# Reordering the prologue of a transformer layer: weights, constants, q/k split, stores and exactness test ahead of batch 0

**Trace summary.** One profiled execution on the slowest core, in us unless ns is written; L12 is line 12 of the kernel. 1 busy time (PEld: TensorE's weight loads), 2 busy tenths in 40 slices (PEclk: granted clock), 3 DMA queues, 4 the chain that ended last, 5 costly groups with the idle time before them and its releaser, 6 DMA issues.

```text
span 1218.8 us, 18416 instructions
## 1 busy us (share of the span) xinstructions
PE 1167.4 (96%) x7335; PEld 807.9 (66%) x7335; DVE 772.8 (63%) x1138; ACT 505.9 (42%) x676; POOL 562.9 (46%) x505
## 2 busy tenths in 40 slices
PE   5579999999999999999999999999999999999997
PEld 3244677757775677856777477765778567775886
DVE  3927666477646776477774776567764777738513
ACT  5257511664127621385115741176313852156311
POOL 4238522465225642376224752256422663246433
PEclk8559999999999999999999999999999999999999
DMA  8961421413244222243214232341322431232000
GB/s 290 326 175 37 140 70 42 121 50 128 64 89 105 87 88 72 54 106 139 70 37 115 60 124 70 89 106 70 104 72 54 106 137 54 55 71 72 1 1 18
DMA packets 44892, 111.72 MB, mean 92 GB/s; under 512 B 8000, under 2 KB 19648, under 8 KB 44736
## 3 DMA queue, kind: packets, MB, share of 16 engines
q1 hardware_dynamic: 40624, 98.68, 28.5%
q10 hardware_dynamic: 4176, 11.80, 2.9%
HBM read 88.95 MB, written 21.50 MB: 91 GB/s over the span
## 4 chain that ended last, share of the span: by engine, by line
PE 86%; DMA 4%; POOL 3%; issue 3%; DVE 3%; SPq 1%; ACT 0%; POOLq 0%; ACTq 0%; DVEq 0%
PE PS L1114 53%; PE PS L1031 9%; PE PS L1000 6%; PE PS L1050 5%; PE PS L945 4%; PE PS L1057 3%; PE PS L962 2%; PE PS L1063 2%; DVE neg_max L728 2%; POOL diag_probs L503 2%; DMA max_rows_d<-max_rows 1%; DMA s_b<-s_dram 1%; DMA x_tok<-x_dram 1%; POOL rstd L516 1%; PE PS L1079 1%
## 5 line engine op out<-in xcount | busy, mean ns | idle before, releaser
L720 DVE TENSOR_REDUCE neg_max<-PS 128x3 f32<-128x1536 f32 x168 | 257.5, 1575 | 65.6 <-PE PS L1000 65.6
L629 ACT ACTIVATE probsT<-PS 128x1024 f32<-128x1024 f32 x256 | 248.0, 1021 | 84.7 <-PE PS L1031 84.7
L490 POOL TENSOR_TENSOR hidA_lo<-hidA_full,hidA_hi 128x512 fp32r<-128x512 f32 x128 | 174.0, 1360 | 231.9 <-DVE hidA_hi L912 186.8
L1114 PE MATMUL PS<-hidA_hi,g 128*128 128x512 f32 x512 | 205.6, 402 | 0.4 <-POOL hidA_lo L490 0.4
L1114 PE MATMUL PS<-hidC_hi,g 128*128 128x512 f32 x512 | 203.9, 398 | 0.0
L1114 PE MATMUL PS<-hidA_lo,g 128*128 128x512 f32 x512 | 200.0, 391 | 0.0
L1114 PE MATMUL PS<-hidC_lo,g 128*128 128x512 f32 x512 | 199.8, 390 | 0.0
L503 POOL TENSOR_TENSOR diag_probs<-probsT,mask 128x512 f32<-128x512 f32 x120 | 157.0, 1313 | 61.3 <-PE PS L1114 31.1
L490 POOL TENSOR_TENSOR hidC_lo<-hidC_full,hidC_hi 128x512 fp32r<-128x512 f32 x64 | 82.3, 1287 | 198.9 <-DVE hidC_hi L912 198.9
L1031 PE MATMUL PS<-stacks 66*128 66x512 f32 x512 | 154.7, 424 | 7.1 <-DMA stacks<-max_rows_d 6.9
L652 ACT ACTIVATE hidC_full<-PS,scales 128x512 f32<-128x512 f32 x64 | 44.2, 690 | 240.0 <-PE PS L1114 240.0
(11 more groups left out here) (120 smaller groups left out, 1606.4 us busy)
## 6 DMA issues: line engine op xcount, KB each, us to landing
stacks<-qk_rows SPq DMA_DIRECT2D x124, 256.0 KB
stacks<-qk_rows SPq DMA_DIRECT2D x248, 128.0 KB
qk_rows<-qk_hi SPq DMA_DIRECT2D x16, 512.0 KB, 2.6
qk_rows<-qk_lo SPq DMA_DIRECT2D x16, 512.0 KB, 3.4
xT_sb<-xT_dram SPq DMA_DIRECT2D x8, 512.0 KB, 4.2
g_raw<-h1T_dram ACTq DMA_DIRECT2D x4, 1024.0 KB, 13.3
g_raw<-h2T_dram ACTq DMA_DIRECT2D x4, 1024.0 KB, 17.8
x_tok<-x_dram SPq DMA_DIRECT2D x8, 512.0 KB, 5.3
```

The lines of the kernel that those rows point to most:

```text
L490: nc.gpsimd.tensor_tensor(lo[:, m, :], full[:, m, :], hi[:, m, :], ALU.subtract).then_inc(lo_done, 1)
L629: nc.scalar.activation(PT[:, s % RING, 2 * pair:2 * pair + 2, :], PS[:, 2 * pair:2 * pair + 2, :], ACT.Exp, scale=SCALE).then_inc(exp_done, 1)
L720: nc.vector.tensor_reduce(NEGM[:, group // 2, at + lo:at + hi], PS[:, 3 * side:3 * side + hi - lo, :], AX.X, ALU.max, negate=True).then_in ...
L1114: ins = nc.tensor.matmul(out, d if swapped else w, w if swapped else d, start=(k == 0 and part == 0), stop=(k == kts - 1 and part == 1))
```

**Old kernel.**

- time, median of 3 (lowest to highest): 1218.53 us (1216.33 to 1222.75)
- profiled execution: its own time, span in the trace: 1220.53 us, 1218.8 us
- busy over the span: PE, DVE, POOL, ACT: 96%, 63%, 46%, 42%
- PE busy, 20 to 30 us and 30 to 80 us: 0.64 of 10 us, 29.28 of 50 us
- granted clock of PE, 20 to 80 us, and from 100 us on: 0.50, 1.00
- share of the 16 DMA engines, 30 to 70 us: 0.96 to 1.04
- first attention exponential, first feed-forward matmul: 74.25 us, 133.30 us

**Reference program.**

```python
q, k, v = x @ Wq.T + bq, x @ Wk.T + bk, x @ Wv.T + bv      # 16 heads of 16
p = softmax(q @ k.T / sqrt(512)) * triu(ones)              # per head
x = layernorm(x + layernorm_gamma_beta(x + p @ v))
h = silu(tlin(x, w1)) * tlin(x, w2)                        # 256 -> 1024, tlin = (x @ w.T) * s
h = gelu(tlin(h, h1)); h = gelu(tlin(h, h2))               # 1024 -> 1024
x = layernorm(x + tlin(h, w3))                             # 1024 -> 256
```

**Change tried.**

- Two pairs of weights instead of three are loaded at the very start; the third goes behind the landing of the first stack with the others (the gate in `sum_lost`'s loop is at piece 2·EARLY − 1, now 3).
- The loads of the identity, the scales, gamma, beta and s3 move from SyncE's queue at the start to ScalarE's queue behind its part of the loads of the first stack. The bias of v keeps its place, with a semaphore of its own. TensorE waits for the constants at unit 8, VectorE and ScalarE ahead of attention 0.
- For batch 0, ScalarE writes only the high part of q and k, and VectorE makes the low part straight from PSUM; before, ScalarE wrote a full copy and GpSimd subtracted.
- The stores of q and k have a semaphore each (`q_stored`, `k_stored`) and are issued in the order q high, q low, k high, k low; the q rows of the first stack are loaded when q is stored, the k rows when k is stored, half of them by ScalarE's queue.
- The store of the first half of the maxima and its load come ahead of the loads of the transposed stack 1.
- The last four pieces are tested (a maximum of the low halves) and rounded by VectorE at the start of its attention 0. The flag is formed at step 8 instead of 14, and TensorE loads it inside the last projections.
- The warm-up of TensorE is 2 products of 512 columns instead of 9 of 128.

```diff
-EARLY = 3
+EARLY = 2
-WARM_UP = 9
+LATE = 4
+WARM_UP = 2
...
@@ sync
-            sp.dma_start(SC[:], ...).then_inc(consts_in, 16)
-            sp.dma_start(BV[:], ...).then_inc(consts_in, 16)
-            sp.dma_start(ID[:], ident).then_inc(consts_in, 16)
-            for t, src in ((GAM, gamma), (BET, beta), (S3, s3)):
-                sp.dma_start(t[:], ...).then_inc(consts_in, 16)
+            sp.dma_start(BV[:], ...).then_inc(bv_in, 16)
...
-            store_rows(0)
-            for g in range(2):
-                load_stacks(0, g, False)
+            for a in range(2):
+                sp.wait_ge(qk_biased, (a + 1) * DT)
+                store_part(a, 0, QKhi_f)
+                sp.wait_ge(qk_split, (a + 1) * DT)
+                store_part(a, 1, QKlo_f)
+            sp.wait_ge(q_stored, 2 * 16)
+            for r1 in range(2):
+                load_q_rows(sp, first_stack, 0, r1, stack_in[0])
+            sp.wait_ge(k_stored, 2 * 16)
+            load_k_rows(sp, first_stack, 0, 0, stack_in[0])
+            load_stacks(0, 1, False)
             for g in range(2, NQUAD):
                 load_rows(lambda rows: RST_f[rows, g - 2, :, :], g, first_rows_in[g - 2])
             load_stacks(0, 0, True)
-            load_stacks(0, 1, True)
             store_max(0, 0)
             load_max(0, 0)
+            load_stacks(0, 1, True)
             load_max(0, 1)
...
@@ gpsimd
-                    if first and s in ROUND_AT:
-                        round_piece(BEFORE + ROUND_AT.index(s))
...
-            split_qk(0, range(2 * DT))
...
@@ scalar
-                    if first and s in TEST_AT:
-                        sum_lost(BEFORE + TEST_AT.index(s))
...
-            bias_qk(0, range(2 * DT))
+            for n in range(2 * DT):
+                act.wait_ge(qk_proj, n + 1)
+                nc.scalar.activation(QKhi[:, n, :], PS[:, bank_qk(n), :], ACT.Identity,
+                                     bias=BQK[:, n:n + 1]).then_inc(qk_biased, 1)
             for n in range(2 * DT):
                 square_qk(0, n)
-            act.wait_ge(consts_in, 16 * N_CONSTS)
+            act.wait_ge(k_stored, 2 * 16)
+            load_k_rows(act, first_stack, 0, 1, stack_in[0])
+            act.dma_start(ID[:], ident).then_inc(consts_in, 16)
+            act.dma_start(SC[:], ...).then_inc(consts_in, 16)
+            for t, src in ((GAM, gamma), (BET, beta), (S3, s3)):
+                act.dma_start(t[:], ...).then_inc(consts_in, 16)
             for n in range(BEFORE):
                 sum_lost(n)
                 if n == 2 * EARLY - 1:
...
+            act.wait_ge(consts_in, 16 * N_CONSTS)
             per_batch(body)
...
@@ vector
+            def test_late(n):
+                dve.wait_ge(pair_in[(BEFORE + n) // 2], 16)
+                nc.vector.tensor_reduce(LOST[:, BEFORE + n:BEFORE + n + 1], halves[:, :, 0], AX.X,
+                                        ALU.max).then_inc(late_summed, 1)
+            def round_late(n):
+                dve.wait_ge(late_summed, n + 1)
+                nc.vector.tensor_copy(w[...], raw[...]).then_inc(late_rounded, 1)
+            def split_first(n):
+                dve.wait_ge(qk_biased, n + 1)
+                nc.vector.scalar_tensor_tensor(out=QKlo[:, n, :], in0=PS[:, bank_qk(n), :], scalar=BQK[:, n:n + 1],
+                                               in1=QKhi_f[:, n, :], op0=ALU.add, op1=ALU.subtract).then_inc(qk_split, 1)
...
+                if first:
+                    for n in range(LATE):
+                        test_late(n)
+                    for n in range(LATE):
+                        round_late(n)
+                    dve.wait_ge(lost_summed, BEFORE)
+                    dve.wait_ge(late_summed, LATE)
+                    nc.vector.tensor_reduce(LOST1[:], ...).then_inc(lost_row_summed, 1)
                 for g in range(NQUAD):
                     if first and g == 2:
-                        dve.wait_ge(lost_summed, len(PIECES))
-                        nc.vector.tensor_reduce(LOST1[:], ...).then_inc(lost_row_summed, 1)
-                    if first and g == 3:
                         dve.wait_ge(lost_all_summed, 1)
...
-            dve.wait_ge(consts_in, 16 * N_CONSTS)
+            dve.wait_ge(bqk_in, 16)
+            for n in range(2 * DT):
+                split_first(n)
+            dve.wait_ge(bv_in, 16)
             dve.wait_ge(consts_set, 5)
             take_v(0)
...
@@ tensor
-                    if b == 0 and s == STEPS - 2:
+                    if b == 0 and s == STEPS // 2:
                         pe.wait_ge(lost_row_summed, 1)
...
                     if b == 0:
                         pe.wait_ge(flag_set, 1)
+                        inexact = pe.value_load(FLAG[0:1, 0:1], min_val=0, max_val=1)
                     project_half(b + 1, 1, 0)
```

More of the change, by code:

```diff
@@ L29 @@
 PIECE = 1024
-EARLY = 3
+EARLY = 2
 AHEAD = 3
-TEST_AT = (1, 3, 5, 7)
-ROUND_AT = (3, 5, 7, 9)
-WARM_UP = 9
+LATE = 4
+WARM_UP = 2
 SCALE = 1.0 / float(S) ** 0.5
@@ L112, in build_program @@
     JUNK = place("low_halves", [P, 2, PIECE], BF16, C + 16 * KB)
-    JUNK_LATE = place("low_halves_late", [P, 2, PIECE], BF16, A + 8 * KB)
     RST, RST_f = both("first_stacks", [P, 2, QUAD, S], A + 8 * KB)
@@ L163, in build_program @@
         consts_in, q_w_in, k_w_in = sem("consts_in"), sem("q_w_in"), sem("k_w_in")
-        v_w_in, bqk_in = sem("v_w_in"), sem("bqk_in")
+        v_w_in, bqk_in, bv_in = sem("v_w_in"), sem("bqk_in"), sem("bv_in")
         pair_in = [sem(f"pair_in{n}") for n in range(11)]
@@ L169, in build_program @@
         chunk_in = [sem("chunk_in0"), sem("chunk_in1")]
-        rows_stored, max_stored, out_stored = sem("rows_stored"), sem("max_stored"), sem("out_stored")
+        q_stored, k_stored = sem("q_stored"), sem("k_stored")
+        max_stored, out_stored = sem("max_stored"), sem("out_stored")
         consts_set, masks_set = sem("consts_set"), sem("masks_set")
@@ L174, in build_program @@
         lost_row_summed, lost_all_summed = sem("lost_row_summed"), sem("lost_all_summed")
+        late_summed, late_rounded = sem("late_summed"), sem("late_rounded")
         flag_set = sem("flag_set")
@@ L289, in build_program, with first_stack, load_q_rows, load_k_rows @@
                   for i in range(raw.shape[1])]
-        BEFORE = len(PIECES) - len(TEST_AT)
-        N_CONSTS = 6
+        BEFORE = len(PIECES) - LATE
+        N_CONSTS = 5
+        def first_stack(rows):
+            return ST_f[rows, 0, 0, :, :]
+        def load_q_rows(engine, stack, group, r1, landed):
+            engine.dma_start(stack(slice(r1, P, 2))[:, 0:2, :].rearrange("m pair s -> m (pair s)"),
+                             qk_rows[0, group].rearrange("side d part e -> (side d part) e")).then_inc(landed, 16)
+        def load_k_rows(engine, stack, group, r1, landed):
+            for r2 in range(2):
+                engine.dma_start(stack(slice(2 * r1 + r2, P, 4))[:, 2:4, :].rearrange("m pair s -> m (pair s)"),
+                                 qk_rows[1, group, :, :, r2, :].rearrange("side d e -> (side d) e")).then_inc(landed, 16)
         @block.sync
@@ L298, in _ @@
             sp.dma_start(WV[:], wvT.rearrange("(t p) m -> p t m", p=P)).then_inc(v_w_in, 16)
-            sp.dma_start(SC[:], scales.rearrange("p (n t) -> p n t", n=4)).then_inc(consts_in, 16)
-            sp.dma_start(BV[:], bv.rearrange("(a d) -> a d", a=1).to_broadcast([P, D])).then_inc(consts_in, 16)
-            sp.dma_start(ID[:], ident).then_inc(consts_in, 16)
-            for t, src in ((GAM, gamma), (BET, beta), (S3, s3)):
-                sp.dma_start(t[:], src.rearrange("(a d) -> a d", a=1).to_broadcast([P, D])).then_inc(consts_in, 16)
+            sp.dma_start(BV[:], bv.rearrange("(a d) -> a d", a=1).to_broadcast([P, D])).then_inc(bv_in, 16)
             def load_rows(stack, group, landed):
                 for r1 in range(2):
[L308 to L312, removed]
+                    load_q_rows(sp, stack, group, r1, landed)
+                    load_k_rows(sp, stack, group, r1, landed)
             def load_stacks(b, group, transposed):
@@ L327, in load_stacks @@
                 if group == 0 and not transposed:
-                    after(sp, rows_stored, b, 4 * 16, 4 * 16)
+                    after(sp, q_stored, b, 2 * 16, 2 * 16)
+                    after(sp, k_stored, b, 2 * 16, 2 * 16)
                 if not transposed:
@@ L357, in store_rows, with store_part @@
                         after(sp, done, b, 2 * DT, (a + 1) * DT)
-                        sp.dma_start(qk_rows[a].rearrange("g side d part (pair s) -> part (g side d) pair s", pair=2)[part],
-                                     values[:, a * DT:(a + 1) * DT, :]).then_inc(rows_stored, 16)
+                        store_part(a, part, values)
+            def store_part(a, part, values):
+                sp.dma_start(qk_rows[a].rearrange("g side d part (pair s) -> part (g side d) pair s", pair=2)[part],
```

(57 more changed lines are left out.)

**After the run.** New time over old: 0.9903, so faster.

The changed kernel takes 1207.44 us (median of 4, 1205.02 to 1210.83) against 1219.86 us before (median of 4): ratio 0.9903, 95% interval 0.9879 to 0.9927. It is faster, by about 12 us. The profiled execution spans 1206.6 us instead of 1218.8 us, and the time comes out of the first 134 us: the first feed-forward product of batch 0 stands at 122.04 us instead of 133.30 us, 11.26 us of the 12.2.

A forecast was written before the change was run, and what follows sets the result against it. Ahead of 134 us PE mostly waits, and the weights of pieces 16 and 17 probably end last; 11 us at the first exponential plus 2 us in attention 0 make 13 us, so 1205.5 us, range 1199 to 1212.5.

The forecast's parts named there:

- One premise: Ahead of 134 us: the change acts where PE (TensorE) mostly waits.
- The first stack: Ahead of batch 0's first score: k stored near 18 us, stack landed near 22.5 us, 7 us sooner.
- The row maxima: VectorE's 32 row maxima, about 1.15 us each, ahead of attention 0: they end near 61 us.
- The store of the maxima out of the way: Ahead of the first exponential: the half maxima's store no longer waits behind transposed stack 1, about 5 us more removed.
- The weights: Probably last ahead of attention 0: pieces 16 and 17 near 61 us, first exponential near 63 us, 11 us sooner.
- the saturated stretch: Ahead of attention 0: it starts sooner, despite one more megabyte behind the gate and ScalarE's seven loads and four tests first.
- Attention 0: In attention 0: the flag's late forming and 2.32 us of issue behind its load mostly go, 2 us more.
- VectorE's late tests: At the start of VectorE's attention 0: some 8 us of tests fit ahead of its first z.
- The strongest way to the other side: VectorE's tests wait for the last pair, landing late, and hold up z and the flag: 1222 us; slower 0.03.

**Why the prediction was right in its time and wrong in two of its terms.**

The forecast was 1205.5 us, 13 us faster; measured were 1207.44 us, 12.4 us faster by the medians. Two terms were mis-sized, and their errors partly cancel; that the sum came so close is in part luck. One premise was misread as well: TensorE was said mostly to wait ahead of 134 us, but it was busy for 95 of the first 134 us, 57 of them in the 60 us from 74 on.

**Main cause.** The change takes 11.26 us out of the work ahead of the first feed-forward product of batch 0 (133.30 to 122.04 us), in three parts. First, ScalarE no longer waits for the row maxima of the scores: before, its tests of weights ended near 69.6 us and it then sat idle 4.6 us until the transposed scores came, which need the maxima; in the changed kernel these run from 60.32 us, ahead of the tests' end. Second, the weights whose tests hold the first exponential (pieces 16 and 17, the last two tested ahead of attention 0) land 2.3 us sooner (67.46 to 65.15 us). Together that is the first exponential at 67.24 instead of 74.25 us. Third, attention 0 from its first exponential to the end of its last takes 39.20 instead of 42.96 us. The rest is 0.5 us behind it.

**The first stack (the rows of q and k that the first scores need): right in kind, 1.1 us off.** k was expected stored near 18 us and the stack landed near 22.5; the store was in at 18.36 us and the first scores ran at 23.62, 5.74 us sooner than before. With the old way of q and k (full copy by ScalarE, low part by GpSimd, all loads behind all stores) they came at 27.72 us; with the third pair of weights and the constants in front again, at 25.69 us. The row maxima were said to end near 61 us; the last ended at 62.77.

**The store of the maxima out of the way: right.** It was said that the store, no longer behind the transposed stack, would stop holding the start. It came back in 6.9 us instead of 17.5. But the place in the queue was not needed for it: with the old order put back the store took 16.1 us again, and because it was issued 6.5 us sooner than before, the first exponential still came at 66.73 us, level with the end of the tests. The other way round is shown in part: with the new order and the old way of q and k, first scores at 27.72 us, the transposed scores ran at 64.42 us, ahead of the tests from 66.91.

**The weights: this term was mis-sized.** Pieces 16 and 17 were expected near 61 us and the first exponential near 63, 11 us sooner; they landed at 65.13 us, and it came at 67.24, 7.0 us sooner. The step that failed is that the saturated stretch (full DMA engines), starting sooner, would make up for one more megabyte behind the gate (the point behind the landing of the first stack from which ScalarE issues the remaining weights) and for ScalarE's seven issues ahead of it. The first load behind the gate was issued 4.0 us sooner than before (25.13 instead of 29.17 us), and only 2.3 us of that reached pieces 16 and 17. With the third pair and the constants both in front again, the weights were tested from 60.37 us and the first feed-forward product came at 118.85 us, 3.19 us sooner than in the changed kernel. With the pair alone in front they were tested from 65.68 us, no sooner; there ScalarE's issues of constants and its tests held the first load behind the gate until 30.31 us, 4.9 us behind the first scores, where in the changed kernel it was 1.5 us. So the two together were priced too low. How much of the missing 4 us is the megabyte and how much the issues stays open: the constants alone were never put in front, and each of these two kernels is read from one profiled execution, the fastest of its four with both in front (1203.44 us, median 1204.71) and the slowest of its four with the pair alone (1208.28 us, median 1205.92). By their ratios, 0.9897 and 0.9893, the two don't differ. The loads behind the gate are issued one for one as the tests of earlier pairs begin, and in the changed kernel three of them in a row took 10.4, 16.2 and 13.2 us while all 16 DMA engines were 0.94 to 1.04 busy. The Trainium skill, page "DMA: Bandwidth & Descriptors", section "Issuing engines are not separate DMA queues", says that transfers started by different engines run on the same 16 DMA engines and interleave, and that another issuing engine saves only issue time; the trace agrees, with full engines in either arrangement, and the five constants took 3.0 us of ScalarE's queue (19.78 to 22.74 us), ahead of the tests that open the gate.

**Attention 0: 2 us were expected, 4.25 came (59.05 to 54.80 us from first exponential to first feed-forward product).** The forecast took it from the late flag and the 2.32 us of issue behind its load, "mostly" gone. The issue shrank only to 1.82 us. The gain is in the steps themselves. With the last four pieces tested by ScalarE and rounded by GpSimd inside attention 0 again, its exponentials took 40.88 us, 1.7 us more than in the changed kernel, and from 84.7 to 100.1 us the chain of waits went over GpSimd with these roundings, as it did before from 95.2 to 110.5 us; in the changed kernel it stays on TensorE. With only the store's order put back they took 41.33 us, 2.1 us more, and there the granted clock was 0.50 from 75 to 80 us where the changed kernel has 0.89. The two add up to the 3.8 us, closer than single executions allow to read (three other kernels with the late part on VectorE and the first tests ahead of attention 0 took 38.96 to 40.03 us). So about half of this gain is the work that left ScalarE and GpSimd, and half the clock, which came back 9 us behind the first exponential instead of 13; the second half was not forecast at all. The late return stands in the two kernels that store the maxima behind both transposed stacks, with TensorE idle for 6.90 and 5.51 us just ahead of the first transposed scores; what brings it about was not tried. The Trainium skill, page "TensorE: Matmul & The Clock Gate", Part 1, says that "the default state is throttled, and activity releases the throttle"; the traces agree, in that 0.89 and 0.98 follow stretches in which TensorE was busy 5.00 of 5 us. But with the store's order put back it was busy 5.00 of 5 us from 70 us on and stayed at 0.50 until 80.

**VectorE's late tests: right.** Some 8 us of tests and roundings of the last four pieces were said to fit ahead of VectorE's first z, the normalized values of the first group of heads; they ran from 69.41 to 80.3 us, 9.2 us of work, and z started at 82.77 us after 2.47 us of waiting for TensorE. The room is small: with the tests of pieces 16 and 17 moved into attention 0 the first exponential came 6.96 us sooner, and the late tests ended at 81.27 us with z directly behind. Only 1.60 us of that gain reached the first feed-forward product, but the chain of waits puts the loss down to ScalarE and GpSimd with the moved work and to the clock, and doesn't name VectorE's tests. The strongest way to the other side, in which these tests hold z and the flag, did not come about.

**What stays open.** The late part put back costs 2.46 us by the first feed-forward product, 2.7 us by the medians and 4.5 us by the ratios (0.994 less 0.9903, of 1218 us). From the first exponential on it is 3.81 us, of which 1.7 us are a fall of the clock to 0.68 in the projection of k. The same fall (0.52, 1.3 us) stands in the kernel with two tests moved into attention 0, whose late part is on VectorE, so it is not shown to be the late part's own; what brings it was not tried. The gain of 3.19 us with pair and constants in front shows in the trace; the ratios (0.9897, 0.987 to 0.9924, against 0.9903, 0.9879 to 0.9927) do not separate the two.

**What to carry to other kernels.**

When a change shortens one of several paths that end at the same point, read from the profile what each of them would take alone: here the scores that wait for the maxima came 12.67 us sooner, but the weights' tests, which had ended only 4.6 us ahead of the first exponential, took over, and 7.0 us came through. Count the issue time of a moved load against the engine that now issues it: five small loads took 3.0 us of the engine whose work opens the next loads; what they cost here alone was not measured. And in a chain of loads in which each waits for the landing of an earlier one, look at when its first issue comes: with one pair fewer in the chain but its first issue 5.2 us later, the last weights came no sooner here.

**What the runs showed of the hardware that had not been expected.**

- The same 32 KB store of maxima took 6.9 us and 16.1 us, by what stood ahead of it in its issuer's queue, while the DMA engines were equally full (share 1.02 to 1.04).
- A delay of 2.3 us at the first loads behind the gate (27.97 against 30.31 us) stood at 5.3 us at the landing of the sixth pair behind it (60.37 against 65.68 us) while the engines were full, in one profiled execution of each kernel.
- In the projection of k the granted clock fell to 0.68 after 2.27 us without products in one kernel and to 0.52 after 1.80 us in another, while 1.82 us and 2.32 us in the same place of the changed kernel and the kernel before brought no fall.
- With the store's order put back TensorE was busy without a gap from 70 to 80 us at a granted clock of 0.50; in the changed kernel the clock was back at 76 us.
